# Attention, routed experts and a gated output: contexts stored feature-major, last stage with four buffers

## What was changed

The contexts are transposed on TensorE during attention, one unit after they are finished, into the PSUM bank that the key tiles' transposes use. VectorE copies the result to a buffer of its own, and it is stored feature-major (scratch ctxT_own in place of ctx_own). The transposes and copies of the last stage go. The last stage has four buffers for x, its transpose, the transposed context and both gathers. The loads of tile qt+3 are issued in iteration qt, after the store of tile qt-1. The bias product goes behind the output matmuls, into PSUM of its own for even and odd tiles. VectorE forms a tile's result after the gated sum of the next tile. The first weight loads wait for the last context's store, as its buffer lies in the ring.

```diff
         f_x = [part(rC, 48 * KB + i * 4 * KB, 4 * KB, F32) for i in range(2)]
+        f_x += [part(rD, 8 * KB + i * 4 * KB, 4 * KB, F32) for i in range(2)]
         f_xT = [part(rC, 56 * KB + i * 2 * KB, 2 * KB, BF16) for i in range(2)]
-        f_ctx = [part(rC, 60 * KB + i * 2 * KB, 2 * KB, BF16) for i in range(2)]
+        f_xT += [part(rD, 16 * KB + i * 2 * KB, 2 * KB, BF16) for i in range(2)]
+        f_cT = [part(rC, 60 * KB + i * 2 * KB, 2 * KB, BF16) for i in range(2)]
+        f_cT += [part(rD, 20 * KB + i * 2 * KB, 2 * KB, BF16) for i in range(2)]
...
-        f_o1 = [part(rA, i * 2 * KB, 2 * KB, BF16) for i in range(2)]
-        f_o2 = [part(rA, 4 * KB + i * 2 * KB, 2 * KB, BF16) for i in range(2)]
-        f_cT = [part(rA, 8 * KB + i * 2 * KB, 2 * KB, BF16) for i in range(2)]
-        f_th = [part(rA, 12 * KB + i * 2 * KB, 2 * KB, BF16) for i in range(2)]
-        f_sg = [part(rA, 16 * KB + i * 2 * KB, 2 * KB, BF16) for i in range(2)]
-        f_y = [part(rA, 20 * KB + i * 4 * KB, 4 * KB, F32) for i in range(2)]
+        f_o1 = [part(rA, i * 2 * KB, 2 * KB, BF16) for i in range(4)]
+        f_o2 = [part(rA, 8 * KB + i * 2 * KB, 2 * KB, BF16) for i in range(4)]
+        f_y = [part(rA, 16 * KB + i * 4 * KB, 4 * KB, F32) for i in range(2)]
+        f_th = [part(rA, 24 * KB + i * 2 * KB, 2 * KB, BF16) for i in range(2)]
+        f_sg = [part(rA, 28 * KB + i * 2 * KB, 2 * KB, BF16) for i in range(2)]
+        ctT = part(rA, 14 * KB, 2 * KB, BF16)
         f_gT = part(rD, 0, 4 * KB, BF16)
...
         psX = e(nc.psum_tensor("psX", [128, 1024], F32))
-        psT = e(nc.psum_tensor("psT", [128, 1024], BF16))
-        psK = e(nc.psum_tensor("psK", [128, 1024], BF16))
+        psP = e(nc.psum_tensor("psP", [128, 1024], F32))
+        psT, psK = psP[:, 0:512].bitcast(BF16), psP[:, 512:1024].bitcast(BF16)
         TK = [psT, psK]
-        HB = [psT[:, :].bitcast(F32), psK[:, :].bitcast(F32)]
+        HB = [psP[:, 0:512], psP[:, 512:1024]]
+        psY = [psX[:, :], psP[:, :]]
         psO = [psS[:, 0:1024], psS[:, 1024:2048], psX[:, :]]
...
                         load_x(i)
-                if is_last(u):
-                    qt = UNITS[u][1]
-                    sp.wait_ge(v_cn, qt + 1)
-                    sp.dma_start(out=d_ctx[qt * 128:(qt + 1) * 128, :], in_=cnb[:, :]).then_inc(o_ctx, 16)
+                if is_last(u - 1):
+                    qt = UNITS[u - 1][1]
+                    sp.wait_ge(v_cT, qt + 1)
+                    sp.dma_start(out=d_cT[:, qt * 1024:(qt + 1) * 1024], in_=ctT).then_inc(o_cT, 16)
+            sp.wait_ge(v_cT, NQT)
+            sp.dma_start(out=d_cT[:, (NQT - 1) * 1024:NQT * 1024], in_=ctT).then_inc(o_cT, 16)
...
             def load_f(qt):
-                sl = qt % 2
+                sl = qt % 4
+                sp.dma_start(out=f_xT[sl], in_=d_xT[:, qt * 1024:(qt + 1) * 1024]).then_inc(l_f[sl], 16)
+                sp.dma_start(out=f_cT[sl], in_=d_cT[:, qt * 1024:(qt + 1) * 1024]).then_inc(l_f[sl], 16)
                 sp.dma_start(out=f_x[sl], in_=d_xq[qt * 128:(qt + 1) * 128, :]).then_inc(l_f[sl], 16)
-                sp.dma_start(out=f_xT[sl], in_=d_xT[:, qt * 1024:(qt + 1) * 1024]).then_inc(l_f[sl], 16)
-                sp.dma_start(out=f_ctx[sl], in_=d_ctx[qt * 128:(qt + 1) * 128, :]).then_inc(l_f[sl], 16)
...
                 if b == NB - 2:
-                    sp.wait_ge(o_ctx, NQT * 16)
+                    sp.wait_ge(o_cT, NQT * 16)
                     load_f(0)
...
             sp.dma_start(out=f_gT[0:8, :], in_=d_gT).then_inc(l_gT, 16)
+            load_f(2)
             for qt in range(NQT):
-                sl = qt % 2
+                if qt >= 1 and qt + 3 < NQT:
...
+                    sp.wait_ge(t_out, qt)
+                    sp.wait_ge(o_y[(qt - 1) % 4], 16 * ((qt - 1) // 4 + 1))
+                if qt + 3 < NQT:
+                    load_f(qt + 3)
                 sp.wait_ge(v_out, qt + 1)
-                sp.dma_start(out=d_y[qt * 128:(qt + 1) * 128, :], in_=f_x[sl]).then_inc(o_y[sl], 16)
-                if qt + 2 < NQT:
-                    sp.wait_ge(o_y[sl], 16 * (qt // 2 + 1))
-                    load_f(qt + 2)
-            sp.wait_ge(o_y[0], 16 * 8)
-            sp.wait_ge(o_y[1], 16 * 8)
+                sp.dma_start(out=d_y[qt * 128:(qt + 1) * 128, :], in_=f_x[qt % 4]).then_inc(o_y[qt % 4], 16)
+            for i in range(4):
+                sp.wait_ge(o_y[i], 16 * 4)
...
                     n = b * NPC + k
-                    if n == 4:
+                    if n == 3:
...
                         g.wait_ge(t_pv, NU)
+                        g.wait_ge(o_cT, NQT * 16)
                     if n >= RING:
...
             for qt in range(NQT):
-                if qt >= 2:
-                    g.wait_ge(v_y, 2 * (qt - 1))
+                if qt >= 4:
+                    g.wait_ge(v_y, 2 * (qt - 3))
                 for sl, dst in ((slot1, f_o1), (slot2, f_o2)):
                     g.indirect_dma_start(
-                        out=dst[qt % 2], out_offset=None, in_=d_os,
+                        out=dst[qt % 4], out_offset=None, in_=d_os,
                         in_offset=bass.IndirectOffsetOnAxis(ap=sl[:, qt:qt + 1], axis=0),
-                        bounds_check=last_slot).then_inc(l_o[qt % 2], 16)
+                        bounds_check=last_slot).then_inc(l_o[qt % 4], 16)
...
+            def turn_c(u, made):
...
+                qt = UNITS[u][1]
+                t.wait_ge(v_cn, qt + 1)
+                t.wait_ge(v_xT, made)
+                for fc in range(8):
+                    x = t.transpose(psK[:, fc * 128:(fc + 1) * 128], cnb[:, fc * 128:(fc + 1) * 128], idb[:, :])
+                x.then_inc(t_cT, 1)
...
+            def turn_k(i, turned):
...
+                t.wait_ge(v_cT, turned)
+                turn(i)
...
             def scores(u, c):
...
             scores(0, 1)
+            made, turned = 24, 0
             for u in range(NU):
...
                 for i in new[0:1]:
-                    turn(i)
+                    turn_k(i, turned)
+                    made += 1
                 if u + 1 < NU:
                     scores(u + 1, 1)
+                if is_last(u - 1):
+                    turn_c(u - 1, made)
+                    turned += 1
                 for i in new[1:2]:
-                    turn(i)
+                    turn_k(i, turned)
+                    made += 1
                 pv(u)
                 for i in new[2:]:
-                    turn(i)
+                    turn_k(i, turned)
+                    made += 1
+            turn_c(NU - 1, made)
...
-            def turn_c(qt):
-                sl = qt % 2
-                t.wait_ge(l_f[sl], 48 * (qt // 2 + 1))
-                if qt >= 2:
-                    t.wait_ge(v_cT, qt - 1)
-                else:
-                    t.wait_ge(a_h, NB * 32)
-                for fc in range(8):
-                    x = t.transpose(TK[sl][:, fc * 128:(fc + 1) * 128], f_ctx[sl][:, fc * 128:(fc + 1) * 128],
-                                    idb[:, :])
-                x.then_inc(t_cT, 1)
...
-            turn_c(0)
             t.wait_ge(l_wo, 16 * 16)
...
                     t.wait_ge(a_ta, qt - 1)
-                if qt + 1 < NQT:
-                    turn_c(qt + 1)
-                if qt:
-                    t.wait_ge(v_y, 2 * qt - 1)
-                for dh in range(2):
-                    x = t.matmul(psX[:, dh * 512:(dh + 1) * 512], f_gT[0:8, qt * 128:(qt + 1) * 128],
-                                 f_b2[0:8, dh * 512:(dh + 1) * 512], start=True, stop=True)
-                x.then_inc(t_yb, 1)
-                for src in range(2):
-                    if src:
-                        t.wait_ge(v_cT, qt + 1)
-                    lhs = f_cT[sl] if src else f_xT[sl]
+                t.wait_ge(l_f[qt % 4], 48 * (qt // 4 + 1))
+                for src, lhs in enumerate((f_xT[qt % 4], f_cT[qt % 4])):
                     for fc in range(8):
...
                 x.then_inc(t_out, 1)
+                if qt >= 2:
...
+                    t.wait_ge(v_y, 2 * (qt - 2) + 1)
+                elif qt == 1:
+                    t.wait_ge(a_h, NB * 32)
+                for dh in range(2):
+                    x = t.matmul(psY[sl][:, dh * 512:(dh + 1) * 512], f_gT[0:8, qt * 128:(qt + 1) * 128],
+                                 f_b2[0:8, dh * 512:(dh + 1) * 512], start=True, stop=True)
+                x.then_inc(t_yb, 1)
...
                     if qt:
-                        v.wait_ge(o_ctx, 16 * qt)
+                        v.wait_ge(t_cT, qt)
                     else:
...
                     v.tensor_scalar_mul(cnb[:, :], c_t, lsum[:, 8:9]).then_inc(v_cn, 1)
...
+            def evac_c(qt):
...
+                v.wait_ge(t_cT, qt + 1)
+                if qt:
+                    v.wait_ge(o_cT, 16 * qt)
+                else:
+                    v.wait_ge(o_sp, 16)
+                v.tensor_copy(ctT, psK).then_inc(v_cT, 1)
...
                     softmax(u + 1)
```

(48 more changed lines are left out.)

## The program it belongs to

```python
xn = layernorm(x)
# attention without values of its own: keys and values are xn
q = xn @ w_dec
attn = softmax(where(j < i, q @ xn.T, -inf))
context = attn @ xn
s = tanh(concat([xn, context]) @ w_out.T + b_out)
# two of eight experts per token
w, idx = top_2(xn @ Wg.T)                  # softmax over the two
o = gelu(xn @ W1[e] + b1[e]) @ W2[e] + b2[e]
g = silu(sum over the two of w * o)
y = x + s * g
```

## The kernel as it stood

| | before |
|---|---|
| time, median of 3 runs | 3139.91 us (3136.15 to 3159.53) |
| span of the profiled execution, slowest core | 3138.5 us (cores: 3091.7 to 3138.5) |
| TensorE busy, share of the span | 77% |
| VectorE, ScalarE, GpSimd busy | 18%, 22%, 21% |
| granted TensorE clock, mean of the slowest core | 0.934 |
| DMA, mean | 142 GB/s |

### Its profile

How to read it: one execution, slowest core, us unless ns; L and a number is a source line. 1 busy time by engine, 2 the same in 40 slices (tenths; PEclk the granted TensorE clock), 3 DMA queues, 4 the chain that set the end, 5 groups by cost and what they waited for, 6 DMA issues and landing times.

```text
span 3138.5 us, 33892 instructions; the slowest of 8 cores (3091.7 to 3138.5 us)
## 1 busy us (share of the span) xinstructions
PE 2401.5 (77%) x12530; PEld 1147.8 (37%) x12530; DVE 562.0 (18%) x859; ACT 704.6 (22%) x1236; POOL 674.2 (21%) x689
## 2 busy tenths in 40 slices
PE   4669988887269888888888888888888888855445
PEld 2334444443135433433443343334334433422112
DVE  4334555566100000000000000000000000012122
ACT  5323444445022112211221121112112211200001
POOL 0210000000224333333333333233333323110000
PEclk9789999999689999999999999999999999976777
DMA  7940110122699999999999999999999999932222
GB/s 194 316 114 14 61 48 31 58 78 78 103 155 176 171 168 175 176 172 173 173 177 169 174 172 177 169 174 174 176 169 174 175 175 184 174 101 80 87 89 79
DMA packets 187196, 446.17 MB, mean 142 GB/s; under 512 B 70888, under 2 KB 71688, under 8 KB 186912
## 3 DMA queue, kind: packets, MB, share of 16 engines
q0 software_dynamic: 92304, 325.43, 61.4%
q1 hardware_dynamic: 94736, 118.57, 15.5%
HBM read 684.59 MB, written 53.51 MB: 235 GB/s over the span
## 4 chain that ended last, share of the span: by engine, by line
PE 67%; another core or an unknown queue 9%; issue 7%; DVE 7%; ACT 5%; DMA 4%; SPq 1%; DVEq 0%; ACTq 0%
PE psS L505 17%; PE psT L489 13%; PE psK L489 12%; PE psX L505 8%; PE psS L426 5%; PE psS L551 4%; PE psX L452 4%; DMA rC<-ctx_own 2%; DVE lsum L701 2%; ACT rD L813 2%; DVE stats L577 1%; DVE stats L576 1%; DMA y<-rC 1%; PE psK L370 1%
## 5 line engine op out<-in xcount | busy, mean ns | idle before, releaser
L505 PE MATMUL psS<-rD,rC 128*128 128x512 bf16 x1536 | 394.7, 379 | 88.8 <-DMA rD<-W2r,widx 86.1
L867 ACT ACTIVATE rC<-psT,b1s 128x384 bf16<-128x384 f32 x288 | 167.1, 580 | 1282.5 <-PE psT L489 1281.7
L756 DVE CAST rC<-psS 128x1024 bf16<-128x1024 f32 x36 | 42.4, 1220 | 1893.9 <-PE psS L505 1893.9
L489 PE MATMUL psT<-rC,rD 128*128 128x384 bf16 x1536 | 283.9, 328 | 117.9 <-DMA rD<-W1r,widx 95.6
L489 PE MATMUL psK<-rC,rD 128*128 128x384 bf16 x1536 | 283.2, 328 | 1.5 <-ACT rC L867 1.5
L333 POOL DMA_INDIRECT rD<-W2r,widx x192 | 192.4, 1002 | 427.9 <-PE psK L489 211.1
L426 PE MATMUL psS<-rD,rB 128*128 128x512 bf16 x1088 | 272.1, 396 | 15.8 <-issue 14.7
L333 POOL DMA_INDIRECT rD<-W1r,widx x192 | 192.4, 1002 | 396.2 <-PE psK L489 186.7
L333 POOL DMA_INDIRECT rA<-W1r,widx x96 | 96.2, 1002 | 827.4 <-PE psX L452 637.5
L452 PE MATMUL psX<-rD,ptb 128*128 128x512 bf16 x1088 | 252.1, 385 | 14.6 <-ACT ptb L848 14.1
L505 PEld LDWEIGHTS psS<-rD,rC 128*128 128x128 bf16 x1536 | 138.9, 97 | 305.7 <-issue 163.7
(11 more groups left out here) (129 smaller groups left out, 1925.9 us busy)
## 6 DMA issues: line engine op xcount, KB each, us to landing
rA<-xk SPq DMA_DIRECT2D x56, 512.0 KB, 3.8
x_sorted<-cnb SPq DMA_DIRECT2D x6, 2304.0 KB, 18.6
o_sorted<-rC SPq DMA_DIRECT2D x54, 256.0 KB
rD<-xq SPq DMA_DIRECT2D x16, 512.0 KB, 4.2
rC<-xq SPq DMA_DIRECT2D x16, 512.0 KB, 3.8
y<-rC SPq DMA_DIRECT2D x16, 512.0 KB, 2.6
rD<-xk SPq DMA_DIRECT2D x8, 512.0 KB, 18.2
xT_own<-rA SPq DMA_DIRECT2D x1, 4096.0 KB
```

The costliest lines, as they stand in the source:

```text
L489: x = t.matmul(HB[ich % 2][:, 0:BT], ring[n % RING][:, fc * 256 + (ich % 2) * 128: fc * 256 + (ich % 2 + 1) * 128], xg[b % 2][:, fc * BT:( ...
L505: x = t.matmul(psO[k][:, dh * 512:(dh + 1) * 512], h_sb[:, ich * BT + k * 128: ich * BT + (k + 1) * 128], ring[n % RING][:, (ich % 2) * 10 ...
L756: v.tensor_copy(ost[n % 6], psO[k]).then_inc(v_o, 1)
L867: s.activation(h_sb[:, ich * BT:(ich + 1) * BT], HB[ich % 2][:, 0:BT], AF.Gelu, bias=b1s[:, (b % 2) * 32 + ich:(b % 2) * 32 + ich + 1]).th ...
```

## Forecast, written ahead of the run

The prediction took TensorE to set the last stage's pace once store and load left its ring, and to bound attention. It summed 3140 - 199 + 28 = 2969 us and predicted 2965 us, range 2925 to 3015.

## Measured

Change in run time: -5.7%.

The changed kernel took 2966.53 us (median of 4 runs, 2953.85 to 3033.58), the kernel before 3138.80 us in the same 4 rounds (3136.15 to 3159.53). The ratio is 0.9427, with a 95% interval of 0.9389 to 0.9464.

The account below looks back on a forecast made before the run.

Parts of the forecast that it names:

- 149 us of tiles and 12 of tail: Last stage: sixteen tiles take 149 us and the tail 12 us, where 360 us were spent, 199 us less.
- The estimate of 9.3 us a tile: Last stage: 7.8 us of TensorE work a tile, raised to 9.3 us as transfers must come two to three times as fast.
- TensorE would set the pace: Last stage: with store and load out of the ring and the rest spanning two tiles, TensorE bounds a tile.
- 7.8 for the matmuls alone: Last stage: 36 matmuls of a tile take 7.8 us at clock 1.00, from four taking 0.86 us.
- the ring of 13 us: Last stage: from the end of a tile's matmuls to its buffer loaded again, about 13 us, now spanning two tiles.
- forecast 25 us more: Attention: eight moved transposes take 1.01 us, sixteen times; with waits for context and shared bank about 25 us more.
- forecast 3 us more: Expert stage: weight loads also wait for the last stored context, token loads get ahead of them; 3 us more, an estimate.
- -199 + 28 = -171: Whole kernel: 199 us less in the last stage, 28 us more in attention and expert stage together.
- The forecast's way to the other side: Crowded ring keeps a tile near 23 us, attention loses 2 us a context more: about 3175 us; slower had chance 0.02.

## Review

### Why the prediction was right, and what in it was mis-sized

The forecast was 2965 us, from a sum of 2969, where the kernel before took 3139.91 us; 2966.53 us was measured, with a ratio of 0.9427 [0.9389, 0.9464].

**Main cause.** The last stage was a ring: matmuls of a tile, tanh, product, sum, store of y, and only behind the store the loads into the same buffer, which TensorE awaited before the next matmuls. It took 359 to 363 us in the kernel before and 148 to 153 us in the changed one. Four buffers with the loads three tiles ahead do this by themselves: with that part alone, and the contexts transposed in the last stage as before, the stage took 145 to 150 us and the kernel 2928 and 2937 us, where the kernel before took 3130 to 3155 on the same chip. The waits of TensorE for a context's load (total us, times, longest) show it, in the slowest core of the kernel before:

```profile
PE psT L524 <- DMA rC<-ctx_own: 89.9, 7, 13.9
PE psK L524 <- DMA rC<-ctx_own: 88.1, 7, 12.9
```

and in the slowest core with four buffers alone:

```profile
PE psT L529 <- DMA rC<-ctx_own: 0.7, 1, 0.7
PE psK L529 <- DMA rC<-ctx_own: 0.5, 1, 0.5
```

That is 178.0 us in 14 of 16 tiles, and 1.2 us in two. The part of the tile that is TensorE's fell too: the 32 output matmuls of a tile that had waited took 8.5 to 9.9 us, at a granted clock of 0.64 to 0.73 in windows of 50 us; with four buffers alone, where they follow each other at a clock of 1.00, they take 7.01 us.

The Trainium skill, page "Perfetto Trace Analysis", section "Optimization Strategy", says that a gap which repeats on the engine that should be saturated can mean too few buffers for the next tile. The trace agrees: the gap came back in 14 of 16 tiles, 13.9 us at the longest, and went with two buffers more.

**The last stage, forecast 149 us of tiles and 12 of tail.** Measured in the slowest core: 140 and 10 us. The estimate of 9.3 us a tile was 8.8. The forecast step that TensorE would set the pace holds for most of the stage: 9 of the 15 steps from one tile to the next take 7.98 us, where the forecast had 7.8 for the matmuls alone. In three tiles the 32 matmuls took 8.45 to 9.18 us, and before three TensorE still waited for a load, 7.25 us together (start, us, in brackets the wait before):

```profile
2844.73 7.07 PE L561 MATMUL psS<-rB,rC 128*128 128x512 bf16 x32 [0.60 <-DMA rC<-xq]
2858.16 8.45 PE L561 MATMUL psS<-rB,rD 128*128 128x512 bf16 x32 [5.40 <-DMA rD<-xq]
2884.78 8.75 PE L561 MATMUL psS<-rB,rC 128*128 128x512 bf16 x32 [1.25 <-DMA rC<-xq]
```

Behind these waits is the queue that stores and loads, as its own records show (start, us, issue):

```profile
2842.25 0.34 SPq L297 DMA_DIRECT2D y<-rD  x1
2849.07 0.32 SPq L264 DMA_DIRECT2D rD<-xT_own  x1
...
2850.43 0.38 SPq L297 DMA_DIRECT2D y<-rD  x1
2859.33 0.32 SPq L264 DMA_DIRECT2D rD<-xT_own  x1
```

A store goes out at 2850.43, its landing takes 8.83 us, and only then, at 2859.33, come the next loads and behind them the next store. Such a round took 8.1 to 11.9 us in the middle of the stage, more than a tile of TensorE.

**The mis-sized term: the ring of 13 us.** The forecast had 13 us from the end of a tile's matmuls to its buffer loaded again, and two tiles to hide them in. It read them in a trace in which a store had the DMA engines to itself, and the 16 stores landed in 2.6 to 2.7 us. In the changed kernel a store takes 2.6 to 8.8 us; loads and gathers of several tiles now run beside it, at 194 to 228 GB/s, which is the likely reason. For the third tile the ring measured 30 us: its matmuls end at 2828.10, its result is formed a tile late and stored at 2842.25, and the tile that takes its buffer starts at 2858.16, after the wait of 5.40 us. Without the tile by which the result is late that is 22 us, where two tiles of TensorE's work are 16. The 7.25 us of waits come from this; the estimate of 9.3 us a tile had room for them.

**Attention, forecast 25 us more.** Measured 22 us on the faster die of one chip (641 to 643 us with the buffers alone, 663 to 666 with the whole change), 24 us in the slowest cores of the kernels before and after. About a third of it is TensorE's own work, two thirds idle time; 12.4 us of waits are key tiles that wait for the bank that a context occupied.

**The expert stage, forecast 3 us more.** From the last product of attention to the last W2 matmul it took 1.4 us more in the slowest cores, 1957 to 1958 us, and 4 us more in the mean of the 8. Inside it something large moved that the forecast named but gave no price of its own: the wait for the first sorted tokens fell from 71-76 us to 12-19, since they are now issued ahead of the weights. It bought next to nothing. When the kernel before was given only this order, the time went from 3168-3173 to 3162-3168 us.

**The sum.** -213 in the last stage, +24 in attention and 2.6 us of small terms make the slowest cores' -186 us, where the forecast had -199 + 28 = -171. The stage's gain was forecast too small by 14 us: 9 us in the tiles, 2 in the tail, and 3 because the stage before was 363 and not 360 us. That the median lies within 2 us of 2965 is luck in part: it stands above the 2953.85 us of the execution in which these terms were read. The forecast's way to the other side, about 3175 us, adds up as 32 us of attention and 3 of the expert stage with the last stage as long as before. It did not come: the longest landing of a store was 8.8 us, the longest wait for a load 5.40 us, and no tile came near 23 us.

**What the forecast did not separate.** It took the change as one. The transposes moved to attention cost 22 us there, and with the buffers in place they save little in the last stage, where the eight transposes of a tile take 0.55 us between matmuls. Undoing the late result alone gave a stage of 141 to 148 us; with it 147 to 160. The buffers alone were 25 us faster than the whole change.

### What to carry to other kernels

A stage in which an engine is half busy, with the same wait in every tile, is a ring: write its steps down, and count how many tiles it spans with one more buffer. A ring may have two locks, and parts of a change that each open one do not add up; do each alone before paying for both. A long wait that vanishes is worth only what the resource behind it was idle: follow the stage to its end before counting it.

### What the runs showed of the hardware

A store of 512 KB landed in 2.6 to 2.7 us when it moved alone, and in 2.6 to 8.8 us in a stage where loads, gathers and stores together moved 194 to 228 GB/s.

The first transposed load of sorted tokens, 0.8 MB, occupied its queue for 3.3 to 3.7 us when it went out before the weight loads (in the changed kernel, and in the kernel before with its tokens first), and for 52.2 us in the kernel before, where weight loads had begun to go out 2.5 us ahead of it (core 3). TensorE then waited 71 to 76 us for it, on all 8 cores, and 7 to 15 us in the other two kernels. The second token load of the changed kernel, with weight loads beside it, took 35.9 us. The Trainium skill, page "DMA: Bandwidth & Descriptors", section "Issuing engines are not separate DMA queues", says that transfers started by the sync and gpsimd engines share the same 16 DMA engines and interleave. The runs agree with that: the tokens go out on one queue, the weights on another, and weight loads already under way still delay the tokens.

In attention one die was some 20 us slower than the other: 638 to 642 against 658 to 674 us in the kernel before, 662 to 664 against 677 to 691 in the changed one, where it was the other die. What makes it so was not tried.
